# A layer with attention and routed experts: the high half of wi by converting DMA transfers, a router in two products a tile, and new orders on every engine

## The chip, the cores and the metric

The kernel runs on one core of a Trainium2 chip. The metric is the time of one execution on the device, in microseconds (us). The engines are TensorE (PE in the rows), VectorE (DVE), ScalarE (ACT), GpSimd (POOL) and SyncE (SP); SyncE here only issues DMA transfers.

## The reference

Input x has 8 sequences of 512 rows of 128 numbers. Each row is normalised to xn, and the result is x plus a cumulative attention of xn (which itself adds xn) plus a layer of experts on xn.

```python
xn = layernorm(x)
# attention
q, k, v = split(rms_norm(xn) @ w_qkv.T)
w  = exp(rms_norm(k))
y  = sigmoid(rms_norm(q)) * cumsum(w * v) / (cumsum(w) + 1e-06)
u, g = split(y @ w_swiglu.T)
attn = xn + (u * silu(g)) @ w_out.T
# experts: 8 experts, 2 chosen a row, 64 slots an expert in each group of 512 rows
probs = softmax(xg @ w_router)
priority = cumsum(one_hot(top_2(probs))) ...        # which slot a row gets
dispatch = one_hot(priority, 64); combine = probs * dispatch
h   = gelu(einsum(einsum(xg, dispatch), wi))        # wi: 8 x 128 x 512
ffn = einsum(einsum(h, wo), combine)                # wo: 8 x 512 x 128
return x + attn + ffn
```

The rows are taken in 8 groups; with 8 sequences of 512 rows a group is one sequence.

## The kernel before

The work goes in four pairs of sequences, n = 0 to 3; g = 0, 1 is the sequence in the pair and j = 0 to 3 the tile of 128 rows in it. The order of the work is written out by hand for each engine as a list of steps: `first_round` does the loads, the weights and the front of pair 0 (normalise, project, route, place), `middle_round(a)` for a = 1, 2, 3 does the back of pair a - 1 (dispatch, attention, experts, combine) with the front of pair a mixed in, and `last_round` does the back of pair 3. Engines wait for each other by semaphores. The eight PSUM banks are given to the steps by tables of numbers (`PROJ_B`, `TW_B`, `EIN_B` and so on), and a step that writes a bank first waits for the last reader of what stood there. `keep_clock(i)` are products of ones that keep TensorE working in the first round.

The steps that matter here, in the order of one pair:

- `load_x` (L239), `statistics` (L968) and `mean_var` (L977) on VectorE, `variance` (L1346) and `deviation` (L1353) on GpSimd, `normalise_x` (L989) on VectorE. GpSimd's `high_x` and `low_x` (L1382, L1387) split xn into an f16 high half and the f16 rest; `transpose_x` (L259) turns both by DMA into xnT. In the first round TensorE turns xn instead (`first_transpose`, L340).
- `project` (L418): q, k and v of a tile, three products of 384 columns (high x high, low x high, high x low). `copy_qkv` on ScalarE takes them out of PSUM; GpSimd's `mean_squares` and `rms` (L1401, L1407) give the scale; `exp_qk` (L796) on ScalarE; `weigh_v` (L1413) on GpSimd gives kv; `add_x` (L1395) adds x and xn, after which the next `load_x` may overwrite x.
- `route` (L381): the router's logits, for each of eight tiles three products of 8 columns into one bank. `copy_logits` (L999), `choose_first`, `choose_second` (L1003 to L1028) on VectorE; `counts_before` (L1424 to L1438) on GpSimd; `positions` (L431, L433) on TensorE; `count` (L1047), `slots` (L1056) and `place` (L1065) on VectorE write the one-hot matrix D, whose two halves are turned by DMA (`transpose_D`, L265); `softmax` (L1037 to L1042) on VectorE, `halves_p` on GpSimd.
- The back: `dispatch(n, g, m)` (L506) multiplies a half m of x with D; `copy_ein` (L828) on ScalarE; `turn_w`, `turn_eq`, `turn_kv` (L443, L465, L455) turn the exponentials and kv into PSUM, where VectorE's `sum_w` (L1078) and `sum_kv` (L1087) scan them; `gates` (L520); `expert_up` (L552), `gelu` (L838), `expert_down` (L576); `swiglu` (L485); `attention_out` (L591); `combine` (L609); `finish` and `store`.

The expert weights wi come as f32 and are used as an f16 high half and an f16 low half. Before, one transfer brings wi (L250), ScalarE rounds four of the eight experts to the high half (L766) and GpSimd the other four (L1341), in the first round, and VectorE's `rest_wi` (L962) takes the difference as the low half for all eight. `expert_up(0, e)` waits for its low half.

## Time and profile before

| | us |
|---|---|
| median of 3 runs | 165.52 (164.52 to 166.07) |
| profiled execution | 160.94 |
| its span, first to last instruction | 159.2 |
| TensorE busy | 146.4 (92% of the span) |
| VectorE busy | 135.2 (85%) |
| ScalarE busy | 119.0 (75%) |
| GpSimd busy | 84.8 (53%) |
| chain that ended last: TensorE, GpSimd, issue, DMA | 38%, 24%, 17%, 8% |

The profile is of one execution, which was 4.6 us shorter than the median of the runs. Busy shares are averages over the span: the first 26 us, in which no engine works without a break, and the rounds after them have to be read apart. A time line gives start and length of each instruction or run of equal instructions; the bracket behind it is how long the engine had been idle before, and who released it.

### The profile page before, as it was taken

The page shows a single profiled execution, that of the slowest core. Times are in us where ns is not written, and L with a number is a line of the kernel's source. Part 1 is how long each engine was busy: PE and PEld are TensorE (multiplying, and loading weights), DVE is VectorE, ACT ScalarE, POOL GpSimd, SP SyncE. Part 2 cuts the span into 40 slices and gives each one's busy share as a digit, 9 for nine tenths or more (in the row PEclk, how much of TensorE's full clock was granted, in tenths as well). Part 3 has the DMA queues.
Part 4 walks back from the last instruction along what each step waited for, and adds up shares of the span by engine and source line. Part 5 has one row for each costly group of instructions (what it writes and reads, how often), then busy time and mean ns, then how long its engine had stood idle before and what let it go on. Part 6 is the DMA issues. An engine that isn't in the chain of part 4 may idle for free.

```text
span 159.2 us, 5039 instructions
## 1 busy us (share of the span) xinstructions
PE 146.4 (92%) x1794; PEld 112.7 (71%) x1794; DVE 135.2 (85%) x340; ACT 119.0 (75%) x361; POOL 84.8 (53%) x130
## 2 busy tenths in 40 slices
PE   5769579989979999999999999999999999999993
PEld 1335224679767697796875886997776968997692
DVE  1777999999996989979999989899999887799543
ACT  3238999598738999996749999979399999993100
POOL 5399868924870299705850899128804995000000
PEclk9999959999999999999999999999999999999999
DMA  4899901990091007940060039900510098000004
GB/s 146 209 363 306 261 5 23 148 230 4 0 106 29 4 4 160 232 139 4 8 124 4 2 68 240 213 17 4 102 32 4 2 218 184 4 0 0 4 0 132
DMA packets 34520, 14.87 MB, mean 93 GB/s; under 512 B 23488, under 2 KB 32448, under 8 KB 34496
## 3 DMA queue, kind: packets, MB, share of 16 engines
q1 hardware_dynamic: 34496, 14.56, 40.5%
q8 instruction: 14, 0.23, 0.6%
q14 instruction: 10, 0.08, 0.2%
HBM read 6.69 MB, written 2.10 MB: 55 GB/s over the span
## 4 chain that ended last, share of the span: by engine, by line
PE 38%; POOL 24%; issue 17%; DMA 8%; DVE 6%; SPq 2%; ACT 2%; POOLq 1%; DVEq 0%; ACTq 0%
PE bank L576 10%; PE bank L418 6%; DMA xnT<-xh 5%; PE bank L485 4%; PE bank L552 4%; POOL rqk L1407 4%; PE bank L609 3%; POOL rstd L1353 3%; POOL xh L1387 3%; DMA xs<-in_L_attn_x_dram 3%; PE bank L591 3%; POOL res L1395 2%; PE bank L506 2%; SPq L265 2%; POOL kv L1413 2%
## 5 line engine op out<-in xcount | busy, mean ns | idle before, releaser
L576 PE MATMUL bank<-wo_sb,hid 128*64 128x128 f32 x512 | 31.5, 276 | 0.0
L576 PEld LDWEIGHTS bank<-wo_sb,hid 128*64 128x64 f32 x512 | 27.6, 137 | 2.6 <-issue 1.4
L778 ACT ACTIVATE sq<-bank 128x128 f32<-128x128 f32 x64 | 18.4, 320 | 8.5 <-PE bank L418 8.5
L552 PE MATMUL bank<-ein_hi,wi_hi 128*128 128x128 f16 x128 | 22.4, 219 | 0.7 <-ACT ein_lo L828 0.7
L552 PE MATMUL bank<-ein_lo,wi_hi 128*128 128x128 f16 x128 | 22.4, 219 | 0.0
L552 PE MATMUL bank<-ein_hi,wi_lo 128*128 128x128 f16 x128 | 22.4, 219 | 0.0
L418 PE MATMUL bank<-w_in,xnT 128*128 128x384 f16 x96 | 19.1, 332 | 2.3 <-DMA xnT<-xh 1.1
L838 ACT ACTIVATE hid<-bank 128x512 f32<-128x512 f32 x32 | 18.2, 597 | 3.8 <-PE bank L576 2.9
L796 ACT ACTIVATE eqw<-qkv,rqk 128x128 f32<-128x128 f32 x64 | 19.1, 389 | 0.0
L506 PE MATMUL bank<-D,xh 128*128 128x512 f16 x64 | 15.6, 379 | 0.4 <-DVE D L1065 0.4
L778 ACT ACTIVATION_READ_ACCUMULATOR sq<-bank 128x1 f32 x64 | 15.4, 250 | 0.0
L418 PEld LDWEIGHTS bank<-w_in,xnT 128*128 128x128 f16 x96 | 8.5, 98 | 9.7 <-issue 2.7
L552 PEld LDWEIGHTS bank<-ein_hi,wi_hi 128*128 128x128 f16 x128 | 12.5, 98 | 2.2 <-issue 1.0
L780 ACT ACTIVATE qkv<-bank 128x256 f32<-128x256 f32 x32 | 14.0, 436 | 0.0
L781 ACT ACTIVATE qkv<-bank,rms_xn 128x128 f32<-128x128 f32 x32 | 13.8, 430 | 0.0
L1407 POOL TENSOR_TENSOR rqk<-msq,minus_half 128x8 f32<-128x8 f32 x8 | 13.1, 1644 | 0.6
L362 PE MATMUL bank<-ones 128*128 128x512 f16 x28 | 10.7, 522 | 2.9 <-POOL rank_i L1326 1.9
L989 DVE TENSOR_SCALAR xn<-xs,mv,rstd 128x128 f32<-128x128 f32 x32 | 12.0, 448 | 1.2 <-POOL rstd L1353 1.2
L609 PE MATMUL bank<-eo_hi,DT 128*128 128x128 f16 x112 | 12.9, 219 | 0.0
L609 PE MATMUL bank<-eo_lo,DT 128*128 128x128 f16 x112 | 12.9, 219 | 0.0
L552 PEld LDWEIGHTS bank<-ein_hi,wi_lo 128*128 128x128 f16 x128 | 12.5, 98 | 0.5
L552 PEld LDWEIGHTS bank<-ein_lo,wi_hi 128*128 128x128 f16 x128 | 12.5, 98 | 0.0
(124 smaller groups left out, 373.7 us busy)
## 6 DMA issues: line engine op xcount, KB each, us to landing
xs<-in_L_attn_x_dram SPq DMA_DIRECT2D x8, 256.0 KB, 3.4
wi_sb<-in_L_ffn_wi_dram SPq DMA_DIRECT2D x1, 2048.0 KB, 10.5
out_dram<-out_sb SPq DMA_DIRECT2D x7, 256.0 KB, 2.7
wq_rows<-in_L_attn_w_qkv_dram SPq DMA_DIRECT2D x1, 192.0 KB, 3.7
ws_rows<-in_L_attn_w_swiglu_dram SPq DMA_DIRECT2D x1, 128.0 KB, 9.5
DT<-D SPq DMA_TRANSPOSE x8, 5.7
...
```

Source lines behind the costliest of these rows:

```text
L418: mm = pe.matmul(bank[PROJ_B[g][j]][:, 0:QKV], xnT[g][:, x_half, j * P:(j + 1) * P], w_in[:, w_half], start=(i == 0), stop=(i == 2))
L506: mm = pe.matmul(bank[EIN_B[g][m]][:], xh[:, g, m, j, :], D[:, g * J + j].rearrange("p e c -> p (e c)"), start=(j == 0), stop=(j == J - 1))
L552: mm = pe.matmul(bank[HID_B[e]][:, f], (wi_hi, wi_lo)[w_half][:, e, f], (ein_hi, ein_lo)[in_half][:, e].rearrange("p g c -> p (g c)"), sta ...
L576: mm = pe.matmul(bank[EO_B[ep]][a * C:(a + 1) * C, g * H:(g + 1) * H], hid[(2 * ep + a) % 4][:, k, g, :], wo_sb[:, 2 * ep + a, k, :], star ...
L609: mm = pe.matmul(bank[ACC_B[g]][:, j * P:(j + 1) * P], DT[:, g * J + j, ep, :], half[:, ep, g, :], start=False, stop=(ep == EP - 1 and i = ...
L778: nc.scalar.activation(sq[g][:, j, i], b[:, i * H:(i + 1) * H], ACT.Square, scale=float(H) ** -0.5, accum_out=ssq[g][:, j, i:i + 1])
L780: nc.scalar.activation(qkv[g][:, j, 0:2 * H], b[:, 0:2 * H], ACT.Copy)
L781: nc.scalar.activation(qkv[g][:, j, 2 * H:], b[:, 2 * H:QKV], ACT.Copy, scale=rms_xn[:, t:t + 1]).then_inc(qkv_read[g], 1)
L796: i = nc.scalar.activation(eqw[g][:, j, m], qkv[g][:, j, m * H:(m + 1) * H], ACT.Exp, scale=rqk[g][:, j, m:m + 1])
L838: nc.scalar.activation(hid[e % 4][:].rearrange("p k g c -> p (k g c)"), bank[HID_B[e]][:], ACT.Gelu_apprx_tanh).then_inc(hid_ready, 1)
L989: i = nc.vector.tensor_scalar(xn[:, t], xs[:, t], mv[:, t, 0:1], rstd[:, t:t + 1], ALU.subtract, ALU.mult)
L1407: nc.gpsimd.tensor_tensor(rqk[g][:].rearrange("p j n -> p (j n)"), msq[g][:].rearrange("p j n -> p (j n)"), minus_half[:], ALU.pow).then_i ...
```

## The change

The high half of wi is no longer rounded by ScalarE and GpSimd. GpSimd issues two transfers, four experts each, that read wi a second time and write it as f16; the first waits until w_qkv has landed. The f32 transfer is cut into the same two halves. VectorE's `rest_wi` waits for both transfers of its half and does six of the eight low halves; experts 2 and 4 are done by GpSimd at the end of its first round (the list `LOW_BY_POOL`).

`route` makes two products a tile instead of three: the high half of x with the router's high and low columns side by side (16 columns), and the low half of x with the high columns (8 columns) added to the first eight. `copy_logits` adds the two groups of eight columns.

w_qkv and the router's weights are loaded ahead of x, the gate's weights ahead of wi. The order of steps changes on all engines in all rounds, and with it the tables of banks and the waits that follow from them. In the first round `project` has a table of banks of its own.

SyncE, the transfers of the first round, before (xs is x, wq_rows w_qkv, ws_rows and wo_rows the gate's weights, DT the turned D):

```order
L239 DMA xs<-in_L_attn_x_dram 128x4x128 x2
L242 DMA wq_rows<-in_L_attn_w_qkv_dram 128x3x128
L243 DMA router<-in_L_ffn_w_router_dram 128x8
L250 DMA wi_sb<-in_L_ffn_wi_dram 128x8x512
L246 DMA ws_rows<-in_L_attn_w_swiglu_dram 128x2x128
L247 DMA wo_rows<-in_L_attn_w_out_dram 128x128
L253 DMA wo_sb<-in_L_ffn_wo_dram 128x32x128
```

and now:

```order
L248 DMA wq_rows<-in_L_attn_w_qkv_dram 128x3x128
L249 DMA router<-in_L_ffn_w_router_dram 128x8
L245 DMA xs<-in_L_attn_x_dram 128x4x128 x2
L252 DMA ws_rows<-in_L_attn_w_swiglu_dram 128x2x128
L253 DMA wo_rows<-in_L_attn_w_out_dram 128x128
L257 DMA wi_sb<-in_L_ffn_wi_dram 128x4x512 x2
L260 DMA wo_sb<-in_L_ffn_wo_dram 128x32x128
```

The two loads of x moved behind w_qkv and the router.

VectorE, from `count` to the first `sum_w` of round 1, before (counted and prio come from `count` and `slots`, D from `place`, wsum from `sum_w`):

```order
L1047 SCALAR_TENSOR_TENSOR counted<-bank,chosen 128x128
L1056 TENSOR_TENSOR prio<-counted 128x128
L962 TENSOR_TENSOR wi_lo<-wi_sb,wi_hi 128x512
L1065 TENSOR_TENSOR D<-prio,slot 128x2048 x2
L962 TENSOR_TENSOR wi_lo<-wi_sb,wi_hi 128x512
L1078 SCALAR_TENSOR_TENSOR wsum<-ones,bank 128x512
```

and now (esum, ersum and probs are the softmax):

```order
L1065 SCALAR_TENSOR_TENSOR counted<-bank,chosen 128x128
L980 TENSOR_TENSOR wi_lo<-wi_sb,wi_hi 128x512
L1074 TENSOR_TENSOR prio<-counted 128x128
L980 TENSOR_TENSOR wi_lo<-wi_sb,wi_hi 128x512
L1083 TENSOR_TENSOR D<-prio,slot 128x2048
L1055 TENSOR_REDUCE esum<-expd 128x8
L1057 RECIPROCAL ersum<-esum 128x8
L1060 TENSOR_TENSOR probs<-expd,ersum 128x64
L980 TENSOR_TENSOR wi_lo<-wi_sb,wi_hi 128x512
L1083 TENSOR_TENSOR D<-prio,slot 128x2048
L980 TENSOR_TENSOR wi_lo<-wi_sb,wi_hi 128x512
L1096 SCALAR_TENSOR_TENSOR wsum<-ones,bank 128x512
```

The two D, which stood together, now have the softmax and a low half between them, and two more low halves stand behind `count`; before, the softmax and five low halves stood ahead of it.

TensorE, the start of round 1, before (D,xh is `dispatch`, ident,eqw are `turn_w` and `turn_eq`, ident,kv is `turn_kv`, pcols,D the gates):

```order
L506 MATMUL bank<-D,xh 128x512 x4
L443 MATMUL bank<-ident,eqw 128x128 x4
L465 MATMUL bank<-ident,eqw 128x128 x4
L506 MATMUL bank<-D,xh 128x512 x4
L455 MATMUL bank<-ident,kv 128x128 x4
L443 MATMUL bank<-ident,eqw 128x128 x4
L506 MATMUL bank<-D,xh 128x512 x8
L465 MATMUL bank<-ident,eqw 128x128 x4
L520 MATMUL bank<-pcols,D 128x4 x32
```

and now:

```order
L525 MATMUL bank<-D,xh 128x512 x4
L460 MATMUL bank<-ident,eqw 128x128 x4
L525 MATMUL bank<-D,xh 128x512 x4
L484 MATMUL bank<-ident,eqw 128x128 x4
L525 MATMUL bank<-D,xh 128x512 x4
L460 MATMUL bank<-ident,eqw 128x128 x4
L470 MATMUL bank<-ident,kv 128x128 x4
L525 MATMUL bank<-D,xh 128x512 x4
L484 MATMUL bank<-ident,eqw 128x128 x4
L539 MATMUL bank<-pcols,D 128x4 x32
```

The first dispatch is now that of g = 0; the two of g = 1 stand in the third and fifth row, and the one in the fifth row waits for `sum_w` of g = 0, which the turn in the second row releases.

The diff, cut to what the next section speaks of:

```diff
-        TW_B, TKV_B, TQ_B = (1, 6), (2, 4), (4, 1)
+        TW_B, TKV_B, TQ_B = (5, 1), (0, 1), (7, 3)
...
-        EIN_B = ((7, 3), (0, 5))
+        EIN_B = ((4, 6), (2, 5))
...
+        WI_PART = (slice(0, E // 2), slice(E // 2, E))
+        LOW_BY_DVE, LOW_BY_POOL = (0, 1, 3, 5, 6, 7), (2, 4)
...
-            def load_wi():
-                sp.dma_start(wi_sb[:], wi.rearrange("e h f -> h e f")).then_inc(wi_in, 16)
+            def load_wi(k):
+                part = WI_PART[k]
+                sp.dma_start(wi_sb[:, part], wi[part].rearrange("e h f -> h e f")).then_inc(wi_in[k], 16)
...
             def middle_round(a):
                 b = a - 1
+                load_x(a, 0)
                 load_x(a, 1)
-                load_x(a, 0)
                 transpose_x(a, 0)
                 transpose_x(a, 1)
                 transpose_D(a, 1)
+                transpose_D(a, 0)
+                store(b, 0)
                 store(b, 1)
-                store(b, 0)
-                transpose_D(a, 0)
...
                 for t in range(GJ):
                     g, j = t // J, t % J
-                    for i, (x_half, w_half) in enumerate(HALVES):
-                        mm = pe.matmul(bank[LOGITS_B][:, t * E:(t + 1) * E], xnT[g][:, x_half, j * P:(j + 1) * P],
-                                       w_router16[:, w_half], start=(t == 0 and i == 0),
-                                       stop=(t == GJ - 1 and i == 2), skip_group_check=True)
+                    tile = slice(j * P, (j + 1) * P)
+                    pe.matmul(bank[LOGITS_B][:, 2 * t * E:2 * (t + 1) * E], xnT[g][:, 0, tile],
+                              w_router16[:].rearrange("p n e -> p (n e)"), start=(t == 0), stop=False,
+                              skip_group_check=True)
+                    mm = pe.matmul(bank[LOGITS_B][:, 2 * t * E:(2 * t + 1) * E], xnT[g][:, 1, tile], w_router16[:, 0],
+                                   start=False, stop=(t == GJ - 1), skip_group_check=True)
...
                 elif (g, m) == (1, 1):
-                    if n > 0:
-                        pe.wait_ge(qkv_read[1], nth(n, J, 2))
+                    pe.wait_ge(wsum_ready[0], n + 1)
...
                 project(0, 1, 1)
                 project(0, 0, 3)
+                project(0, 1, 2)
                 turn_w_gate()
-                project(0, 1, 2)
-                keep_clock(8)
+                positions(0)
                 project(0, 1, 3)
-                keep_clock(9)
-                positions(0)
...
                 project(a, 0, 0)
+                attention_out(b, 0)
                 project(a, 0, 1)
                 project(a, 0, 2)
-                attention_out(b, 0)
+                project(a, 0, 3)
                 route(a)
                 project(a, 1, 0)
-                project(a, 0, 3)
+                swiglu(b, 1)
                 project(a, 1, 1)
-                swiglu(b, 1)
+                expert_down(b, 3)
                 project(a, 1, 2)
-                expert_down(b, 3)
                 project(a, 1, 3)
                 positions(a)
...
             def rest_wi(e):
-                if e in WI_BY_POOL:
-                    dve.wait_ge(wi_hi_by_pool, WI_BY_POOL.index(e) + 1)
-                else:
-                    dve.wait_ge(wi_hi_ready, WI_BY_ACT.index(e) + 1)
+                dve.wait_ge(wi_in[e // (E // 2)], 16)
+                dve.wait_ge(wi_hi_in[e // (E // 2)], 16)
...
-                nc.vector.tensor_copy(logits[:].rearrange("p t e -> p (t e)"),
-                                      bank[LOGITS_B][:, 0:GJ * E]).then_inc(logits_ready, 1)
+                nc.vector.tensor_reduce(logits[:], bank[LOGITS_B][:, 0:GJ * 2 * E].rearrange("p (t n e) -> p t e n", n=2, e=E),
+                                        AX_X, ALU.add).then_inc(logits_ready, 1)
...
+            def load_wi_high(k):
+                if k == 0:
+                    pool.wait_ge(wq_in, 16)
+                part = WI_PART[k]
+                nc.gpsimd.dma_start(wi_hi[:, part], wi[part].rearrange("e h f -> h e f")).then_inc(wi_hi_in[k], 16)
...
             def first_round():
+                load_wi_high(0)
+                load_wi_high(1)
                 variance(0)
                 deviation(0)
                 square_of_xn(0)
                 rms_of_xn(0)
+                high_x(0, 0)
                 high_x(0, 1)
                 low_x(0, 1)
-                round_wi(2)
-                round_wi(4)
-                high_x(0, 0)
-                round_wi(5)
                 low_x(0, 0)
-                round_wi(7)
+                counts_before(0)
                 mean_squares(0, 0)
                 rms(0, 0)
-                counts_before(0)
                 mean_squares(0, 1)
                 rms(0, 1)
                 weigh_v(0, 0)
                 add_x(0)
                 halves_p(0)
+                rest_wi(2)
                 weigh_v(0, 1)
+                rest_wi(4)
```

On VectorE, in the middle rounds, `statistics` and `mean_var` now stand ahead of `mix(b, 0)`, and `normalise_x(a, 0)` and `normalise_x(a, 1)` have `eo_high(b, 0)`, `sum_kv(b, 1)` and `eo_low(b, 0)` between them.

## Rows read from the trace of the kernel before

**Rows 1.** Busy time of each engine in rounds 1 and 2, then granted clock, DMA share, GB/s

```profile
26.15:61.16 35.01, 33.24 (x438) 26.98 (x439) 32.26 (x80) 28.01 (x87) 21.02 (x29) 1.00 0.41 64
61.16:94.65 33.49, 33.16 (x441) 26.91 (x439) 31.04 (x81) 28.65 (x89) 19.80 (x29) 1.00 0.37 80
```

**Rows 2.** Time line of TensorE in round 1: start, length, idle time before and releaser

```profile
33.61 0.22 PE L552 MATMUL bank<-ein_hi,wi_hi 128*128 128x128 f16 x1 [0.69 <-ACT ein_lo L828]
...
47.83 1.64 PE L418 MATMUL bank<-w_in,xnT 128*128 128x384 f16 x9 [1.06 <-DMA xnT<-xh]
```

**Rows 3.** Time line of the first 13 us, all engines

```profile
0.79 1.00 SPq L239 DMA_DIRECT2D xs<-in_L_attn_x_dram  x2
...
1.84 0.50 SPq L242 DMA_DIRECT2D wq_rows<-in_L_attn_w_qkv_dram  x1
...
3.81 1.65 DVE L968 BATCH_NORM_STATS2 stats<-xs 128x6 f32<-128x128 f32 x8 [2.35 <-issue]
...
6.40 0.20 POOL L1346 TENSOR_SCALAR var_eps<-mv 128x8 f32<-128x8 f32 x1 [3.43 <-DVE mv L977]
...
11.26 0.62 POOL L1382 TENSOR_SCALAR xh<-xn 128x512 f16<-128x512 f32 x1
...
11.97 1.16 POOL L1387 TENSOR_TENSOR xh<-xn,xh 128x512 f16<-128x512 f32 x1
```

**Rows 4.** Time line from 13 to 32 us, VectorE, GpSimd and SyncE's queue

```profile
13.57 0.23 DVE L999 COPY logits<-bank 128x64 f32<-128x64 f32 x1 [0.93 <-PE bank L381]
...
18.70 0.23 DVE L1020 TENSOR_TENSOR chosen<-cand,top_rank 128x64 f16<-128x64 f32 x1
...
20.02 0.22 POOL L1424 TENSOR_SCALAR before<-chosen 128x32 f16<-128x32 f16 x1
...
22.43 0.56 POOL L1438 TENSOR_TENSOR before<-before,total 128x16 f16<-128x16 f16 x3
...
23.73 0.29 DVE L1047 SCALAR_TENSOR_TENSOR counted<-bank,chosen 128x128 f32<-128x128 f32 x1
...
24.26 0.69 DVE L962 TENSOR_TENSOR wi_lo<-wi_sb,wi_hi 128x512 f16<-128x512 f32 x1
24.88 2.35 DVE L1065 TENSOR_TENSOR D<-prio,slot 128x2048 f16<-128x2048 f16 x2
26.12 5.84 SPq L265 DMA_TRANSPOSE DT<-D  x2
...
27.15 1.76 DVE L962 TENSOR_TENSOR wi_lo<-wi_sb,wi_hi 128x512 f16<-128x512 f32 x1
28.83 1.21 DVE L1078 TENSOR_TENSOR_SCAN wsum<-ones,bank 128x512 f32<-128x512 f32 x1
```

**Rows 5.** Time line of the same steps in round 2

```profile
84.47 0.23 DVE L999 COPY logits<-bank 128x64 f32<-128x64 f32 x1
...
87.58 0.23 DVE L1020 TENSOR_TENSOR chosen<-cand,top_rank 128x64 f16<-128x64 f32 x1
...
87.90 0.22 POOL L1424 TENSOR_SCALAR before<-chosen 128x32 f16<-128x32 f16 x1 [6.11 <-DVE chosen L1020]
...
89.32 0.57 POOL L1438 TENSOR_TENSOR before<-before,total 128x16 f16<-128x16 f16 x3
...
90.02 0.22 PE L431 MATMUL bank<-chosen,earlier 128*128 128x128 f16 x1
```

**Rows 6.** Busy time by stretch, columns as in rows 1

```profile
8.00:12.00 4.00, 2.68 (x13) 1.24 (x12) 2.91 (x10) 1.19 (x2) 3.59 (x8) 1.00 1.03 362
20.50:22.00 1.50, 1.33 (x4) 0.53 (x5) 1.50 (x4) 1.50 (x10) 1.26 (x4) 0.50 0.00 0
```

**Rows 7.** Chain of work that ended last, in order of time: start, length, what

```profile
53.72 0.49 PE bank L418 x3
...
83.85 0.59 PE bank L381 x24
```

**Rows 8.** Time line of TensorE at the start of the last round

```profile
129.76 2.75 PE L506 MATMUL bank<-D,xh 128*128 128x512 f16 x12
...
134.47 0.22 PE L552 MATMUL bank<-ein_hi,wi_hi 128*128 128x128 f16 x1
```

342 lines of the change are left out of this document (179 added, 163 removed).

## The prediction

> **What bounds the kernel now.** I read the stretches of the rounds first, then TensorE's idle times in its time line, then the time line of the first 30 us on VectorE, GpSimd and SyncE, then the same steps in round 2, where little disturbs them.
>
> From 26.15 us on TensorE is the bound: round 1 takes 35.01 us with TensorE busy for 33.24, round 2 takes 33.49 with 33.16 [rows 1]. Only two idle times of any size stand there, both in round 1: 0.69 us for ScalarE's copy of ein_lo and 1.06 us for the transposed x [rows 2]. So the change can save in three places: the 26 us before TensorE's stream begins, these two waits, and TensorE's own work.
>
> In the first 26 us a chain across the engines sets the end. x is issued at 0.79 as the first transfer on SyncE's queue; VectorE's statistics start at 3.81, GpSimd's variance at 6.40 [rows 3]; the router's logits are copied at 13.57; the choice of the experts ends with the second "chosen" at 18.93; GpSimd counts what stands ahead of each row from 20.02 to 22.99; TensorE's positions follow, "counted" starts at 23.73, and the two D are written from 24.88 to 27.23 [rows 4]. Choice and count are slow here: from logits to chosen 5.36 us against 3.34 in round 2 (84.47 to 87.81), the count 2.97 against 1.99 (87.90 to 89.89) [rows 4, 5]. Where GpSimd and VectorE both read SBUF they slow each other: a low half of wi took 0.69 us at 24.26, but 1.76 at 27.15, beside GpSimd's kv [rows 4].
>
> In round 2 TensorE's positions start at 90.02, 0.13 after the count that they need [rows 5]. So the chain of route, choice, count and positions is there as long as TensorE's own work, and what TensorE saves behind route is not the round's.
>
> **The change part by part.** All sums go by the profiled execution, 160.94 us with a span of 159.2. The median of the runs shown is 165.52; I carry the difference of the sum over to it.
>
> *The head.* w_qkv and the router's weights now go ahead of x. x takes the places that began at 1.84, where w_qkv stood; it began at 0.79 [rows 3]. I take +1.05 for the variance (7.45), the normalised x and the logits. w_qkv itself is off the path on both sides.
>
> *GpSimd's two converting issues* stand ahead of its variance and wait for w_qkv, which should land near 3.5: x was there at 3.81 from the same place with more bytes. No row shows a DMA issued by GpSimd. The nearest are SyncE's: 0.50 us for w_qkv [rows 3], 5.84 for two transposes [rows 4]. At 0.50 each GpSimd is free at 4.5, at 2.92 each at 9.3, and the variance is due at 7.45: 0 to +1.9. I take 0, as an issue of plain rows is nearer to w_qkv's than to a transpose, and keep +1.9 for the range.
>
> *The transfers.* wi, 2.1 MB, is now read twice, the second time to be written as half the bytes. Its f32 loads start when x, w_qkv and the small weights (0.9 MB) are through, at some 6 us by my count; from 8 to 12 us the rows show 362 GB/s with the DMA engines full [rows 6]. So 4.2 MB take 11.6 us: the first halves of both are there by 12, the second by 17.6. VectorE asks for the first at 18.3 and for the second at 22.5 (below). Their cover is 6 and 5 us, wo's load behind them is used first in expert_down(0): nothing is charged. A converting transfer has no row, so by bounds: if each byte read costs twice a plain one, the second halves come at 23.4 (+1.0); at a quarter of the rate, on their own queue, at 29 (+6.6).
>
> *Choice and count.* route loses 8 of 24 products; the 24 take 0.59 us [rows 7], so 0.2 goes. The logits copy (0.23 [rows 5]) becomes a sum over twice the columns, between 0.23 and 0.5; I take 0.3. It starts at 13.57 + 1.05 - 0.2 = 14.4. GpSimd's halves of x start at 11.26 + 1.05 and are four operations, two of 0.62 and two of 1.16 [rows 3], with no wi between them, so they end at 15.9: the first 1.5 us of the choice still runs at the slow rate. That makes 3.9 us, chosen at 18.3, 0.6 earlier. The count now stands ahead of the rms on GpSimd and starts at once instead of 1.1 us later; VectorE's low halves run beside part of it, so I price it at 2.4, between 1.99 and 2.97. It ends at 20.75, positions are through at 21.4, "counted" starts at 21.45 instead of 23.73: 2.3 us gained.
>
> *What stands behind it on VectorE.* Before: counted, prio, a low half (0.69), two D (2.35), a low half (1.76), wsum (1.21), to 30.04 [rows 4]. Now one more low half stands ahead of the first D, and the softmax (three small operations, 0.7) and a low half between the two. D for g = 0 is ready at 21.45 + 0.6 + 2 x 0.69 + 1.2 = 24.6, that for g = 1 at 24.6 + 0.7 + 0.7 + 1.2 = 27.2, and wsum ends at 27.2 + 1.0 + 1.2 = 29.4: 0.6 earlier, not 2.3.
>
> *TensorE at the start of round 1.* It starts at 24.7, then waits twice: the second dispatch needs the D of g = 1 (27.2), and the third, dispatch(1, 1), now needs wsum, as its bank is the one that turn_w(0) wrote. From 29.45 on come two dispatches, three transposes and the gates; in the last round three dispatches (2.75), as many transposes and the gates go from 129.76 to 134.47 [rows 8], so 3.8 us: the first expert product at 33.3 against 33.61 [rows 2]. Of the 2.3 us 0.3 is left.
>
> *The rest of round 1.* The x of round 1 was held by SyncE's two D transposes, which kept its queue until 31.96 [rows 4]. Issued at 24.6 and 27.2, at the same 2.92 each, they are through at 30.5, where GpSimd's sum of x, for which the load waits too, also ends. So x lands 1.4 us earlier, its statistics stand ahead of mix, and the two normalisations are apart. By my walk down VectorE's row the transposed x of g = 0 comes with TensorE's arrival and that of g = 1 as it gets to route: the wait of 1.06 shrinks to about 0.6, and round 2 starts 0.7 earlier in all, the 0.3 above among it.
>
> *Rounds 2 and 3.* TensorE's work is 0.2 shorter. But route now stands behind one projection more (0.49 [rows 7]), so the logits come 0.3 later, the copy is 0.1 longer, and only 0.13 was spare. I take +0.2 a round, between -0.2 (the choice keeps up) and +0.5 (wsum also holds dispatch(1, 1)).
>
> *The last round* has the same work on TensorE in another order, and its waits come out within 0.3 of TensorE's arrival: 0. *ScalarE* loses four roundings of wi, but projection (1, 3) now stands behind positions, so the exponentials start about when they did: 0.
>
> Sum: -0.7 + 2 x 0.2 = -0.3 us, and 165.52 - 0.3 = 165.2.
>
> **The rivals.**
>
> *Faster: the backlog on VectorE melts.* If the low halves run at 0.69 undisturbed and the count in 1.99, "counted" is at 21.05, wsum at 28.7 and the first expert product at 32.5 (-1.1); the wait for the transposed x goes (-1.1), and the later rounds keep the 0.2 less 0.05 for the dispatch (-0.3): -2.5, so 163.0. For it: GpSimd's four roundings are gone, and its two low halves come after 30 us. Against it: kv still falls on a low half, and the D of g = 1 has to pass the softmax and a low half.
>
> *Slower: GpSimd is held by its converting issues.* Place: ahead of the variance. It decides from 2.0 us an issue on (3.5 + 2 x 2.0 = 7.5). At 2.92 all that follows is +1.9: 167.1. For it: each transfer has more rows than w_qkv. Against it: the nearer row is 0.50. The Trainium skill ("SBUF — State Buffer", section "SBUF: two separate sides") has VectorE and GpSimd lock a shared port pair for a whole instruction, so that GpSimd can't write the descriptors of its transfers while VectorE holds it. The trace agrees with the lock, as the low half at 1.76 beside kv shows; of descriptors no run here shows anything. By that rule the issues would be stretched if they reached into VectorE's normalising, and the time would lie nearer to this rival's.
>
> *Slower: the converting transfers crawl.* Place: the third low half on VectorE, rest_wi(5), ahead of the first D. It decides once the second half lands after 22.5. At half the rate 166.2, at a quarter 171.8. For it: the trace has no such queue. Against it: 5 us of cover.
>
> *Slower: the clock falls.* Between 20.5 and 22 us the granted clock was 0.50, the level of 1.2 GHz [rows 6], when TensorE had been waiting more than working. The two waits that I put at the start of round 1 are 2 us together; 3.5 us of its stream at that level cost 1.8: 167.
>
> **How the numbers follow.** A measurement here tells about 1%, 1.65 us, from no change. The forecast, 165.2 with a range of its own of 163.9 to 166.6, gets 0.43, all of it "same". Faster gets 0.30, at 162 to 163.8. The slower ones get 0.27: GpSimd's issues 0.12, the transfers 0.10, the clock 0.05. The range, 162.0 to 168.4, leaves out the slow end of the transfers and a little of the fast end.
>
> **What would show it.** Right: the variance at 7.4, chosen at 18.3, counted at 21.5, the two D at 24.6 and 27.2, waits of TensorE ahead of the second and third dispatch, the first expert product within 0.5 us of 33.3, rounds 2 and 3 of 33.5 to 33.8. Wrong: a variance after 8.5, or VectorE waiting for a DMA ahead of a low half (then the slower rivals), or no wait at the start of round 1 and rounds of 33.3 (then the faster).

## The result and the profile after

The changed kernel takes 165.43 us (median of 20 runs, 164.72 to 168.97), the kernel before 164.42 (20 runs, 161.13 to 168.86). The ratio is 1.0253, with an interval of 1.0215 to 1.0291: slower by 2.5%. (The kernel before scatters over 8 us, so the two medians lie nearer to each other than the ratio, which sets only undisturbed runs against each other.) The forecast was no change. The profiled executions, 165.46 against 160.94, differ by 4.5 us, and it is this difference that the rows below are asked about.

First the stretches, cut as in [rows 1] at the first dispatch of each round: busy time of PE, PEld, DVE, ACT and POOL, granted clock, DMA share, GB/s, of the kernel after.

```profile
25.75:63.77 38.02, 33.48 (x430) 26.52 (x431) 33.92 (x85) 29.82 (x92) 23.48 (x31) 1.00 0.34 59
63.77:98.36 34.59, 33.57 (x434) 26.47 (x432) 30.11 (x81) 28.73 (x89) 19.21 (x29) 1.00 0.36 78
98.36:132.82 34.46, 33.31 (x433) 26.50 (x431) 30.13 (x81) 28.83 (x89) 19.21 (x29) 1.00 0.43 78
```

The head got 0.40 us shorter (25.75 against 26.15). Round 1 takes 38.02 against 35.01 (+3.01), round 2 34.59 against 33.49 (+1.10) [rows 1], round 3 34.46 against 33.38 (+1.08), the last stretch 30.88 against 31.17 (-0.29). TensorE is busy 0.15 to 0.41 us longer a round; the rest of what was added is idle time. The time line of TensorE has it, in rows that end with the idle time and its releaser:

```profile
22.55 0.22 PE L444 MATMUL bank<-chosen,earlier 128*128 128x128 f16 x1 [2.01 <-POOL before L1461]
25.75 1.04 PE L525 MATMUL bank<-D,xh 128*128 128x512 f16 x4 [0.70 <-DVE D L1083]
27.66 0.66 PE L460 MATMUL bank<-ident,eqw 128*128 128x128 f32 x4 [0.88 <-ACT eqw L821]
31.01 1.02 PE L525 MATMUL bank<-D,xh 128*128 128x512 f16 x4 [1.39 <-DVE wsum L1096]
45.78 1.97 PE L598 MATMUL bank<-wo_sb,hid 128*64 128x128 f32 x32 [0.34 <-DVE eo_lo L1192]
50.37 0.66 PE L431 MATMUL bank<-w_in,xnT 128*128 128x384 f16 x3 [1.84 <-DMA xnT<-xh]
81.76 0.44 PE L598 MATMUL bank<-wo_sb,hid 128*64 128x128 f32 x4 [0.53 <-DVE eo_lo L1192]
119.42 0.66 PE L431 MATMUL bank<-w_in,xnT 128*128 128x384 f16 x3 [0.95 <-DMA xnT<-xh]
```

Where before had 0.69 and 1.06 us in round 1 [rows 2], there are now waits of 0.88, 1.39, 0.34 and 1.84. From the time line of the other engines, the steps that the prediction names:

```profile
4.04 1.74 POOL L1359 DMA_DIRECT2D wi_hi<-in_L_ffn_wi_dram  x2 [1.07 <-DMA wq_rows<-in_L_attn_w_qkv_dram]
...
7.65 0.20 POOL L1369 TENSOR_SCALAR var_eps<-mv 128x8 f32<-128x8 f32 x1 [1.87 <-DVE mv L995]
...
16.27 0.29 DVE L1017 TENSOR_REDUCE logits<-bank 128x64 f32<-128x128 f32 x1 [1.18 <-PE bank L392]
...
19.24 0.22 DVE L1038 TENSOR_TENSOR chosen<-cand,top_rank 128x64 f16<-128x64 f32 x1
...
22.86 0.29 DVE L1065 SCALAR_TENSOR_TENSOR counted<-bank,chosen 128x128 f32<-128x128 f32 x1 [0.83 <-PE bank L446]
...
26.83 1.22 DVE L1083 TENSOR_TENSOR D<-prio,slot 128x2048 f16<-128x2048 f16 x1
27.97 1.76 DVE L980 TENSOR_TENSOR wi_lo<-wi_sb,wi_hi 128x512 f16<-128x512 f32 x1
...
25.04 4.91 ACT L821 ACTIVATE eqw<-qkv,rqk 128x128 f32<-128x128 f32 x16
...
29.14 2.80 POOL L1418 TENSOR_TENSOR res<-xs,xn 128x1024 f32<-128x1024 f32 x1
...
32.01 1.72 SPq L245 DMA_DIRECT2D xs<-in_L_attn_x_dram  x2
...
35.36 1.65 DVE L1133 TENSOR_TENSOR ya<-kvsum,rden 128x512 f32<-128x512 f32 x1
...
37.53 1.63 DVE L986 BATCH_NORM_STATS2 stats<-xs 128x6 f32<-128x128 f32 x8
...
45.58 4.35 SPq L266 DMA_TRANSPOSE xnT<-xh  x2
```

Both converting issues are done at 5.78 and the variance starts at 7.65, as forecast (7.45). Then the logits come at 16.27 instead of 14.4, and the steps behind them are late by 0.9 to 1.6 us.

### The profile page after: what moved, and what is told of

The parts are those of the page before. It is cut to its first block, busy times and chain, and to the rows that moved or that the text cites. A ratio compares the mean times of both kernels' runs of the same rounds, so it can differ in the third digit from the quotient of the medians.

```text
span 163.7 us, 4981 instructions
## 1 busy us (share of the span) xinstructions
PE 146.6 (90%) x1762; PEld 111.9 (68%) x1762; DVE 129.7 (79%) x338; ACT 117.4 (72%) x357; POOL 84.4 (52%) x130
## 3 DMA queue, kind: packets, MB, share of 16 engines
q0 software_dynamic: 1056, 1.05, 3.8%
## 4 chain that ended last, share of the span: by engine, by line
POOL 30%; PE 30%; issue 20%; DMA 9%; DVE 8%; POOLq 1%; DVEq 0%; SPq 0%
DMA xnT<-xh 7%; POOL rqk L1430 6%; PE bank L598 5%; POOL rstd L1376 4%; PE bank L431 4%; POOL kv L1436 4%; PE bank L574 3%; PE bank L637 3%; PE bank L613 3%; POOL res L1418 3%; POOL xh L1410 2%; PE bank L525 2%; POOL wi_lo L1364 2%; POOL before L1461 2%; DMA wq_rows<-in_L_attn_w_qkv_dram 2%
## 5 line engine op out<-in xcount | busy, mean ns | idle before, releaser
L525 PE MATMUL bank<-D,xh 128*128 128x512 f16 x64 | 16.3, 379 | 2.3 <-DVE wsum L1096 1.4
L802 ACT ACTIVATION_READ_ACCUMULATOR sq<-bank 128x1 f32 x64 | 14.9, 241 | 0.0
L1096 DVE TENSOR_TENSOR_SCAN wsum<-ones,bank 128x512 f32<-128x512 f32 x8 | 9.8, 1219 | 5.7 <-PE bank L460 5.6
L1447 POOL TENSOR_SCALAR before<-chosen 128x32 f16<-128x32 f16 x4 | 1.2, 309 | 22.3 <-DVE chosen L1038 22.3
## 6 DMA issues: line engine op xcount, KB each, us to landing
wi_hi<-in_L_ffn_wi_dram POOLq DMA_DIRECT2D x2, 512.0 KB, 14.1
```

The costliest lines, as they stand in the source:

```text
L525: mm = pe.matmul(bank[EIN_B[g][m]][:], xh[:, g, m, j, :], D[:, g * J + j].rearrange("p e c -> p (e c)"), start=(j == 0), stop=(j == J - 1))
L802: nc.scalar.activation(sq[g][:, j, i], b[:, i * H:(i + 1) * H], ACT.Square, scale=float(H) ** -0.5, accum_out=ssq[g][:, j, i:i + 1])
```

## The experiments

Two theories were set against each other first: that the converting transfers or GpSimd's issues of them cost the time, or that the new orders do. From e9 on there was a third, which the first eight runs brought up: loads of TensorE's own program that fall into the transposes of x.

**Each part alone.** e1 is the kernel before with the converting transfers alone (the roundings go, wi is loaded in two halves; the diff is cut to the issue):

```diff
+            def load_wi_high(k):
+                if k == 0:
+                    pool.wait_ge(wq_in, 16)
+                part = WI_PART[k]
+                nc.gpsimd.dma_start(wi_hi[:, part], wi[part].rearrange("e h f -> h e f")).then_inc(wi_hi_in[k], 16)
```

> The kernel before with one part of the change: wi's high half by two converting transfers issued by GpSimd behind w_qkv, wi loaded in two halves, the eight roundings on ScalarE and GpSimd gone; all low halves stay on VectorE and every order stays. Theory (the loss is made by the new orders, not by the transfers): GpSimd's roundings no longer run beside the choice, so the second chosen starts 0.5 to 1.5 us earlier than 18.70; the second halves are there before VectorE asks for the fifth low half; first expert product between 32.5 and 33.7 (33.61 before), span 158.0 to 159.3 (159.2 before). Rival (the transfers cost the time): VectorE waits for a DMA ahead of a low half or TensorE for wo, first expert product at 34.5 or later, span 160.5 or more.

169.12 us, ratio 1.0448 (1.0372 to 1.0523). GpSimd's time line in e1:

```profile
6.23 1.75 POOL L1334 DMA_DIRECT2D wi_hi<-in_L_ffn_wi_dram  x2 [3.25 <-DMA wq_rows<-in_L_attn_w_qkv_dram]
8.04 0.20 POOL L1339 TENSOR_SCALAR var_eps<-mv 128x8 f32<-128x8 f32 x1
```

In the old order w_qkv lands behind x, at 6.2; the issues that wait for it hold GpSimd until 7.98, and the variance starts at 8.04 instead of 6.40 [rows 3]. This is the predicted rival "GpSimd is held", true in this order and not in the changed kernel's. The granted clock was 0.50 from 12.0 to 18.8 us, and "counted" came at 27.47. So the transfers need w_qkv ahead of x; how much of the loss is the clock's, the run doesn't tell apart. No wait for a transfer was seen.

e2 is the kernel before with the router in two products and the summing copy of the logits:

```diff
-                    for i, (x_half, w_half) in enumerate(HALVES):
...
+                    pe.matmul(bank[LOGITS_B][:, 2 * t * E:2 * (t + 1) * E], xnT[g][:, 0, tile],
+                              w_router16[:].rearrange("p n e -> p (n e)"), start=(t == 0), stop=False,
```

> The kernel before with one part of the change: the router in two products a tile instead of three, the logits copied as a sum over two columns. Theory: 0.2 us less on TensorE in each of three rounds, 0.07 us more for the logits, which nothing waits for in rounds 2 and 3: span 158.5 to 159.2, ratio 0.995 to 1.000. Rival (the longer copy sits on the path through choice and count, and positions are waited for): each round 0.1 to 0.3 longer, span 159.5 to 160.

166.9 us, 1.0137 (0.9927 to 1.0347): inconclusive by its interval. But 16 products took 0.40 us where 24 took 0.61, and yet the transposed x was waited for by 1.27 us in round 1 and, new, by 1.60 in round 3: a change that only takes products away came with transfers that were late. In each of the two rounds a load of the kind treated below fell into it.

e11 is the changed kernel with ScalarE and GpSimd rounding wi again (`load_wi_high` out, `round_wi` of experts 0, 1, 3, 6 on ScalarE and 2, 4, 5, 7 on GpSimd), all orders kept:

> The changed kernel without the converting transfers: wi's high half is rounded again, four parts by ScalarE and four by GpSimd, at about the places of before; everything else stays. Theory (in the changed order of the head the transfers take away 2.7 us of ScalarE and as much of GpSimd, and cost no engine anything): the exponentials on ScalarE start 1.5 to 2.7 us later than 25.04, the first expert product at 36.0 to 37.5 instead of 34.85, span 165 to 166.5. Rival (the transfers delay the small weights and x, and crowd the DMA engines: 290 GB/s at full engines against 362): without them x's statistics and w_gate come earlier, first expert product at 34.0 to 35.0, span 162.8 to 163.8.

167.47 us, 1.0251 (1.0178 to 1.0324). TensorE's row in e11:

```profile
29.24 1.11 PE L462 MATMUL bank<-ident,eqw 128*128 128x128 f32 x4 [1.98 <-ACT eqw L827]
```

Without the transfers the exponentials come later (the wait of 1.98 was 0.88), and the gates of round 1 stand at 35.49 against 34.05. That these 1.4 us are what the transfers gain is not shown: in e11 the granted clock was 0.50 from 28.8 to 32.2, and products there took longer (1.11 for four turns, 0.66 in the changed kernel). By ratio (1.0251 for 1.0253) and by median (167.47 for 165.43) the kernel is no faster without them: the transfers are not the loss.

e10 puts VectorE's order of the middle rounds of before into the changed kernel:

```diff
                 denominator(b, 0)
-                sum_w(b, 1)
                 sum_kv(b, 0)
+                sum_w(b, 1)
...
-                softmax(a)
```

> The changed kernel with VectorE's order of the middle rounds as it was before (TensorE, ScalarE, GpSimd and SyncE keep the new orders and the first and last round stay). Theory (VectorE's order makes the transposed x late: the second sum of w waits for TensorE ahead of everything, the two normalisations are apart): first projection of the rounds 0.5 to 1.5 us earlier against the gates, rounds 33.8 to 34.9, span 161.0 to 162.5. Rival (the new orders of the engines fit each other, the old one on one engine makes new waits): span 163.7 or more.

183.04 us, ratio 1.1158 (1.107 to 1.1247). TensorE's time line of round 1 in e10:

```profile
44.63 0.22 PE L574 MATMUL bank<-ein_hi,wi_hi 128*128 128x128 f16 x1 [1.65 <-ACT hid L862]
...
49.72 0.22 PE L574 MATMUL bank<-ein_hi,wi_hi 128*128 128x128 f16 x1 [1.07 <-DVE kvsum L1105]
...
53.81 2.05 PE L613 MATMUL bank<-w_back,s 128*128 128x128 f32 x8 [2.77 <-DVE eo_lo L1192]
```

The orders of the engines fit one another; one engine's can't be put back alone, so this tells nothing of what the new order costs.

**The head.** e16 loads x ahead of w_qkv again:

```diff
-                load_w_in()
                 load_x(0, 1)
                 load_x(0, 0)
+                load_w_in()
```

> The changed kernel with x loaded ahead of w_qkv and the router again; GpSimd's converting transfers still wait for w_qkv. Theory (x behind w_qkv costs the head about 1 us, but is what lets GpSimd issue its transfers ahead of the variance): statistics 0.8 to 1.0 us earlier, w_qkv 1.0 to 2.5 us later, so that the two issues (1.74 us) end between 6.5 and 8.0 and the variance (7.65) gains 0 to 0.5 or loses 0.4; first gates within 0.6 us of 34.05, span 163.2 to 164.3. Rival (x alone sets the head): variance at 6.5 to 6.8, first gates at 33.0 to 33.2, span 162.6 to 162.9.

165.42 us, 1.0271 (1.0182 to 1.036): the same. GpSimd's time line in e16:

```profile
6.02 1.75 POOL L1359 DMA_DIRECT2D wi_hi<-in_L_ffn_wi_dram  x2 [3.04 <-DMA wq_rows<-in_L_attn_w_qkv_dram]
7.83 0.20 POOL L1369 TENSOR_SCALAR var_eps<-mv 128x8 f32<-128x8 f32 x1
```

The statistics start 0.9 earlier (3.95) and the issues give it back: the variance is at 7.83. The price of 1.05 us for x's later load is what this order pays in any case. (The gates of round 1 came at 33.09 instead of 34.05 all the same: TensorE's pace rose earlier, which is treated below e14.)

e4 takes three groups of keep-clock products (products of ones that nothing uses) away, from between the first transposes and the first projection:

```diff
                 first_transpose(0)
-                keep_clock(6)
                 first_transpose(1)
-                keep_clock(7)
-                keep_clock(8)
                 project(0, 0, 0)
```

> The changed kernel without the three groups of keep-clock products (6, 7 and 8, two products each) that stand between the first transposes and the first projection. Theory (they are on the path from x to the logits): logits copied at 14.4 to 15.2 instead of 16.27, chosen 1 to 1.8 us earlier, counted at 21.2 to 22.0 instead of 22.86; of this 0.5 to 1.3 reaches the first expert product (34.85), as VectorE's low halves stand between; span 162.3 to 163.2. Rival 1 (the logits wait for the transposed x on VectorE and ScalarE, the products only fill): logits within 0.3 us of 16.27, span within 0.3 of 163.7. Rival 2 (they hold the clock): the granted clock falls to 0.5 for some stretch in the first 25 us and the span grows past 163.7.

166.26 us, 1.0221 (1.0087 to 1.0354): no gain. TensorE's time line in e4:

```profile
14.67 3.04 PE L431 MATMUL bank<-w_in,xnT 128*128 128x384 f16 x9
...
17.50 1.06 PE L368 MATMUL bank<-ones 128*128 128x512 f16 x2
...
27.61 0.66 PE L460 MATMUL bank<-ident,eqw 128*128 128x128 f32 x4 [1.79 <-ACT eqw L818]
```

The logits came 1.4 us earlier (14.85): the products do stand in their way. But now nine projections took 3.04 us where nine took 1.64 in [rows 2], as TensorE kept its slow pace until 18.7 us (treated below e14); ScalarE's exponentials started as late as before (24.98 against 25.04) and turn_w(0) waited 1.79 for them. The first expert product came 0.67 earlier, and round 1 took it back.

**The starts of the rounds and VectorE's order.** e3 puts the dispatch that waits for wsum behind the next two steps, and ScalarE's copies in that order:

```diff
                 turn_eq(b, 0)
-                dispatch(b, 1, 1)
                 turn_w(b, 1)
...
                 dispatch(b, 0, 1)
+                dispatch(b, 1, 1)
```

> The changed kernel with dispatch(b, 1, 1), whose bank waits for wsum, two places later on TensorE in the middle rounds: behind turn_w(b, 1), turn_kv(b, 0) and dispatch(b, 0, 1); the two copies of ein change places with it. Theory (that wait holds up turn_w(b, 1), by it VectorE's second wsum, and by that the statistics and the transposed x): the wait of 1.39 at the start of round 1 goes, first expert product at 33.5 to 34.0 instead of 34.85; in each round VectorE's wait ahead of the second wsum (0.85) goes and the wait for the transposed x shrinks by 0.3 to 0.85; span 160.5 to 162.0 instead of 163.7. Rival (the loss lies elsewhere: in eo_lo, in the count, in transposes that land late of themselves): first expert product earlier, but the next round starts within 0.3 us of where it did, span 163.0 to 163.7.

165.54 us, 1.0232 (1.0123 to 1.0341). The wait for wsum (1.39) went, and 0.36 for an exponential came; the first expert product stood at 34.70 instead of 34.85, and the first projection of round 1 at 50.42 instead of 50.37. The theory fell: behind that wait stand others.

e5, e6 and e7 each move one step of the middle rounds: eo_low(b, 0) ahead of sum_kv(b, 1); the statistics ahead of first_mix and denominator(b, 1); route ahead of projection (0, 3).

```diff
                 eo_high(b, 0)
-                sum_kv(b, 1)
                 eo_low(b, 0)
+                sum_kv(b, 1)
```

> The changed kernel with eo_low(b, 0) ahead of sum_kv(b, 1) on VectorE in the middle rounds. Theory (after the run with the later dispatch: what TensorE gains ahead of the transposed x it waits for there): TensorE's wait for eo_lo ahead of expert_down(b, 2) (0.34, 0.53 and under 0.1 in rounds 1 to 3) goes, the wait for the transposed x grows by as much in rounds 1 and 3; only round 2 keeps some 0.3: span 163.2 to 163.8 (163.7). Rival (these waits are a loss of their own): span 162.4 to 162.9.

164.04 us, 1.0102 (1.003 to 1.0173). The waits for eo_lo are gone, and a new one of 1.17 for the transposed x came in round 2. But the first of the two DMA transposes of x also landed after 3.4 us in round 1 and 3.2 in round 3, instead of 4.7 and 4.3, so the gain can't be put down to the order alone.

```diff
                 den_by_inverse(b, 0)
-                first_mix(b, 0)
-                denominator(b, 1)
                 statistics(a, 0)
                 statistics(a, 1)
                 mean_var(a)
+                first_mix(b, 0)
+                denominator(b, 1)
```

> The changed kernel with the statistics of the next x and mean_var ahead of first_mix(b, 0) and denominator(b, 1) on VectorE in the middle rounds. Theory (the transposed x is late because VectorE reaches the statistics late in round 1, 37.53 against 35.69 before, behind two products that GpSimd's low halves stretch): statistics of round 1 at 35.6 to 36.3, the first projection of round 1 (50.37) 1.0 to 1.8 earlier; rounds 2 and 3 gain at most 0.3, as x itself lands there; span 162.0 to 162.9 instead of 163.7. Rival (y comes late for swiglu(b, 0) and TensorE waits there instead, or the variance is stretched on GpSimd): round 2 starts within 0.3 us of where it did, span 163.3 to 164.0.

166.36 us, 1.0246 (1.0149 to 1.0343): no gain in all. From gates to gates round 1 took 34.19 us, 1.58 less than in the changed kernel; rounds 2 and 3 gave it back, as TensorE waited 1.82 for hid at 80.81 and 1.51 for the transposed x in round 3.

```diff
-                project(a, 0, 3)
                 route(a)
+                project(a, 0, 3)
```

> The changed kernel with route(a) ahead of project(a, 0, 3) in the middle rounds, as it was before. Theory (route behind one projection more makes TensorE wait for the count at positions, 0.26 a round): logits 0.49 earlier, that wait goes, the second softmax of the projections comes no earlier; 0.2 to 0.3 a round, span 162.8 to 163.2. Rival 1 (route waits for the transposed x of g = 1 and holds the projection behind it): a wait of TensorE at route, span 163.6 to 164.5. Rival 2 (ScalarE, not the count, is late at the turn of a round): the 0.26 moves to the dispatches, span 163.5 to 163.7.

166.1 us, 1.0224 (1.0139 to 1.0308): no gain; route now waited 0.64 for the second transposed x. Then the edits of e3, e5, e6 and e7 together:

> The changed kernel with four places of its orders changed at once: the later dispatch(b, 1, 1), eo_low(b, 0) ahead of sum_kv(b, 1), the statistics ahead of first_mix(b, 0), and route(a) ahead of project(a, 0, 3). Theory (several late things stand one behind the other, so that each alone gives little): 1.5 to 3.0 us in all, span 160.7 to 162.2, ratio to the kernel before 1.005 to 1.018. Rival (the loss is made in the first 25 us, by head and transfers, and the rounds only carry it): span 163.0 to 163.7, ratio 1.022 to 1.026.

163.6 us, 1.0102 (1.0024 to 1.018), no more than e5 alone; here too the first transpose landed earlier in rounds 1 and 3 (3.3 and 3.5 us). No order alone or with others came back to before.

**Loads of the program.** What sorted the runs was not the step that was moved. The profile's list of queues has one named "instruction": 14 packets, 0.23 MB, 16 KB each. In some rounds one of them moves in the midst of the two DMA transposes of x. So e9 adds 40 products of 4 columns, into a bank that is free, before positions(0), and moves every later load of TensorE's program to another place:

```diff
                 turn_w_gate()
+                pe.wait_ge(qkv_read[1], nth(0, J, 0))
+                for _ in range(40):
+                    pe.matmul(bank[3][:, 0:4], ones16[:], ones16[:, 0:4], start=True, stop=True)
                 positions(0)
```

> The changed kernel with 40 very small products on TensorE (4 columns each, into a bank that nothing reads) in its wait ahead of the first positions (2.01 us idle there). Theory (the transposed x of rounds 1 and 3 lands late because a 16 KB piece of instructions, of the 14 that queue q8 brings, is loaded in the middle of the transpose: at 47.5 and 116.3, with landings of 3.9 and 3.7 us against 3.0 in round 2 where none falls; the pieces are TensorE's, so 80 instructions more ahead of them bring each load some 2.3 us earlier in the program): the loads fall ahead of the transposes, landings of 3.0 to 3.2 in rounds 1 and 3, the waits of 1.84 and 0.95 for the transposed x shrink by 0.9 to 1.3 each, span 161.3 to 162.3 instead of 163.7. Rival (the load only happens to fall there, or it isn't TensorE's): landings and waits as before, span 163.5 to 164.5.

163.71 us (12 runs), 1.0054 (0.9991 to 1.0118): about 1% less than the changed kernel's 165.43, for 40 products more. (The two ratios lie 2% apart, but each has other runs of the kernel before under it.) The DMA view around the transposes of round 1, 5 us in 40 slices (busy tenths, GB/s), then a queue, then issues with the time to landing, after:

```profile
DMA  0000000002999999999990000000000300289999
GB/s 0 0 0 0 0 0 0 0 0 59 209 221 219 203 223 201 332 201 172 78 6 0 0 0 4 6 10 8 10 10 10 46 0 0 45 184 209 229 209 217
...
q8 instruction: 1, 0.02, 1.3%
...
xnT<-xh SPq DMA_TRANSPOSE x2, 3.9
```

and in e9:

```profile
DMA  0000000002999999999710000000000000299999
GB/s 0 0 0 0 0 0 0 0 0 45 209 225 217 211 221 213 197 205 195 142 19 0 0 0 0 0 0 0 0 0 0 0 0 0 51 215 223 213 217 223
...
xnT<-xh SPq DMA_TRANSPOSE x2, 3.0
```

With the load (the slice of 332 GB/s has its bytes) the first transpose doesn't end: it trickles at 4 to 10 GB/s for 1 us more and closes with a burst of 46. Without it, nothing moves there. The view gives the median of the two landings: the first transpose took 4.7 us instead of 3.0, the second 3.1 and 3.0. From one round's gates to the next, e9 takes 34.37, 35.35 and 32.99 us against 35.77, 34.57 and 34.07: 1.40 and 1.08 less in rounds 1 and 3, where the load left the transpose, and 0.78 more in round 2, where one now fell into it (its first transpose landed after 4.8 us). The sign follows the load in all three rounds.

Over the 60 pairs of all profiled executions, the first of the pair lands after 3.0 to 3.1 us where no such load starts between its issue and its landing (29 pairs), and after 4.0 to 5.3 where one starts 0.8 to 2.6 us behind the issue (20). In nine the load starts within 0.45 us of the issue: then the issue itself takes 1.7 to 2.3 us instead of 1.2, and the landing comes at 3.2 to 4.4. (In the two pairs that are left, one load started just ahead of the issue and one late, and the first landed after 3.0 and 3.1.) The kernel before has one too, in round 1 (4.4 us for the first), and its wait of 1.06 [rows 2] goes with it:

> The kernel before with 18 very small products on TensorE ahead of its eighth keep-clock group, and nothing else. Theory (its own wait of 1.06 us for the transposed x in round 1 is a load of instructions too): the load falls 1 to 2 us earlier, landing of the transposes of round 1 at 3.0 to 3.3 instead of 4.0, round 1 at 33.6 to 34.1 instead of 34.86, span 157.9 to 158.7 (159.2), ratio 0.990 to 0.998. Rival 1 (x itself is late there): wait and span as before. Rival 2 (the load of round 2 moves into the second transpose): round 2 at 34 or more, span 159 to 160.

e13 is the kernel before with 18 such products ahead of keep_clock(8). It took 165.29 us, with no ratio, and its profiled execution lost time in the head, so the total is inconclusive. Inside it the pair of round 1 landed in 3.0 us and gates to gates took 33.74 us against 34.86 in before: 1.12 less. Round 3, where no load delayed a transpose, took 34.64 against 33.33, with a wait of 1.45 for y: rounds also differ by other waits. So the change went, in the profiled executions, from one such load to two.

e14 adds 64 small products instead of 40, to look for a place without any:

> The changed kernel with 64 instead of 40 of the small products. Theory: every load of 16 KB in rounds 1 to 3 stays clear of the transposes, round 1 at 34.2 to 34.6, round 2 at 34.3 to 34.7 (35.35 with 40 products, 34.57 without), round 3 at 32.9 to 33.4; span 161.0 to 161.8 instead of 163.7, ratio 1.006 to 1.012; what is left to the kernel before, some 2 to 2.5 us, is then made at the start of round 1 and at eo_lo, positions and the dispatches. Rival (a load falls into a transpose again): the round concerned 0.7 to 1.4 longer, with a landing of 3.6 or more.

164.02 us, 1.0187 (1.0117 to 1.0257), 0.3 us over e9 by the medians. The load moved into round 2 again (the first transpose landed after 4.0 us, and TensorE waited 0.93). Rounds 1 to 3 took 34.38, 34.46 and 33.84 us: round 2 with its load no longer than in the changed kernel without one, and round 3, free of loads in both, 0.85 longer than in e9. So a load delays the transpose by 1.0 to 2.3 us, but what that costs the round depends on what else waits there. Its profiled execution, at 162.65 some 1.4 us under its median, shows something else. TensorE's time line in the head, after:

```profile
10.93 1.09 PE L344 MATMUL bank<-ident,xn 128*128 128x128 f32 x4 [0.72 <-DVE xn L1007]
11.81 1.06 PE L368 MATMUL bank<-ones 128*128 128x512 f16 x2
12.67 1.06 PE L344 MATMUL bank<-ident,xn 128*128 128x128 f32 x4
13.52 1.84 PE L368 MATMUL bank<-ones 128*128 128x512 f16 x4
```

and in e14, whose head is the same up to there:

```profile
10.69 0.63 PE L344 MATMUL bank<-ident,xn 128*128 128x128 f32 x4 [1.56 <-DVE xn L1010]
11.16 0.59 PE L368 MATMUL bank<-ones 128*128 128x512 f16 x2
11.71 0.63 PE L344 MATMUL bank<-ident,xn 128*128 128x128 f32 x4
12.18 1.03 PE L368 MATMUL bank<-ones 128*128 128x512 f16 x4
```

The same products take half as long. VectorE's time line in e14 then stands where the forecast put it:

```profile
14.49 0.29 DVE L1020 TENSOR_REDUCE logits<-bank 128x64 f32<-128x128 f32 x1 [0.79 <-PE bank L392]
...
21.50 0.29 DVE L1068 SCALAR_TENSOR_TENSOR counted<-bank,chosen 128x128 f32<-128x128 f32 x1 [1.63 <-PE bank L446]
```

(14.4 and 21.45 were forecast). The first dispatch is at 24.39 instead of 25.75: 1.36 us are TensorE's pace in the head. Both waits at the start of round 1 are there too:

```profile
26.76 1.04 PE L525 MATMUL bank<-D,xh 128*128 128x512 f16 x4 [0.57 <-DVE D L1086]
...
29.66 1.02 PE L525 MATMUL bank<-D,xh 128*128 128x512 f16 x4 [1.43 <-DVE wsum L1099]
```

The slow pace is the common case: of the 15 profiled executions with the new orders, 12 ran TensorE's first transposes at it. Eleven of them had the logits at 15.8 to 17.7 us, and e4, without the products, at 14.85; e14, e15 and e16, at the fast pace, had them at 14.5 to 14.9. Of the five with the old orders, e13 ran both transposes at the slow pace and e1 one; whether the new orders bring it on, no run tests.

The orders were tried again with the loads moved by 64 products: all four edits (e15), those of e3 and e5 (e17), and e17 with route earlier and the two normalisations side by side, to bring the second transpose nearer to the first (e18).

> The kernel of the four places (later dispatch(b, 1, 1), eo_low(b, 0) ahead of sum_kv(b, 1), statistics ahead of first_mix(b, 0), route ahead of project(a, 0, 3)) with the 64 small products. Theory (without stalls the orders decide: the waits for eo_lo and wsum go, route waits for the second transpose): 0.3 to 1.0 us less than the changed kernel with the 64 products alone, span 160.3 to 161.3. Rival (route's wait for the second transpose gives it back): equal within 0.3 us or more.

164.76 us, 1.0183 (1.0026 to 1.0341). Only one load touched a transpose, at the issue in round 2, and it landed after 3.5 us; the head ran at the fast pace. The profiled span is 160.7, still longer than before's 159.2. Route waited 0.34 to 0.75 a round and the turned exponentials 0.6.

> The changed kernel with the 64 small products, the later dispatch(b, 1, 1) and eo_low(b, 0) ahead of sum_kv(b, 1); route and the statistics stay where the change put them. Theory (these two orders are what is left): first gates 0.8 to 1.0 us earlier than with the products alone (32.69 there), rounds 33.7 to 34.3, span 159.0 to 160.2. Rival (the transposed x bounds the rounds whatever stands ahead of it): rounds 34.3 to 34.9, span 160.3 to 161.

163.89 us, 1.0184 (1.0113 to 1.0255). The head ran at the slow pace, and the transposed x was still waited for by 1.01 in round 1, though no load fell into its transpose.

```diff
                 normalise_x(a, 0)
+                normalise_x(a, 1)
                 eo_high(b, 0)
```

> As the run before, with the two normalisations of x side by side on VectorE again and route(a) ahead of project(a, 0, 3). Theory (the second normalisation behind eo_high, eo_low and sum_kv brings the second transposed x 1.0 us later): the second transpose starts moving 3.25 us after the first is issued instead of 4.25, route doesn't wait, rounds 33.4 to 34.0, span 158.4 to 159.6. Rival (GpSimd's halves and VectorE's second normalisation slow each other, and eo_low comes late for expert_down(b, 2)): waits for eo_lo of 0.5 or more, rounds 34.3 or more.

166.0 us, 1.0322 (1.024 to 1.0404). The second transpose did come nearer (issued 2.04 us behind the first in round 1, 3.24 in e17), but eo_lo was waited for by 1.98, 0.54 and 1.55 us: the rival was right.

**A faster version.** e12 is the kernel before with the router in two products, as in e2, and 24 small products ahead of keep_clock(8), to move the loads out of the transposes:

```diff
                 project(0, 1, 2)
+                for _ in range(24):
+                    pe.matmul(bank[1][:, 0:4], ones16[:], ones16[:, 0:4], start=True, stop=True)
                 keep_clock(8)
```

> The kernel before with the router in two products a tile, and 24 very small products on TensorE (4 columns each, into a bank that nothing reads) ahead of its eighth keep-clock group. Theory (the router's two products alone cost time only because 16 instructions fewer a round bring a load of TensorE's instructions into the transpose of round 3: TensorE waited 1.60 us there in that run, 0 in the kernel before): with the 48 instructions put back ahead, no load of 16 KB falls into the transpose of round 3, and perhaps none into that of round 1; round 3 of 33.1 to 33.4, round 1 of 33.8 to 34.9, span 157.8 to 159.3. Rival (the two products themselves are slower): round 3 of 34.3 or more, span 160 or more.

162.03 us (159.75 to 164.44), ratio 0.9838 (0.9741 to 0.9936): faster than the kernel before, by how much is open; the changed kernel was not run beside it. The pairs landed in 3.2 (a load at the first issue), 3.0 and 3.0 us, against 4.3, 3.0 and 4.0 in e2. How much of it is the router and how much the place of the loads, its one profile, with a granted clock of 0.50 from 20.4 to 23.9 and from 37.5 to 40.9 us, doesn't tell.

## Why the prediction was wrong

It forecast -0.3 us and +4.5 came: 3.3 up to the start of round 2 (63.77 where 61.16 - 0.7 was forecast), 1.8 in rounds 2 and 3 (+2.2 instead of +0.4), -0.3 in the last.

*The head: one step failed.* Right were the price of x's later load (7.65 for 7.45), GpSimd's issues at no cost (two in 1.74 where 0.50 each was taken, but free at 5.78, ahead of the variance), the choice (19.46 - 16.27 = 3.2 us, even shorter than the 3.9, as GpSimd's halves of x were through at 16.07, ahead of the late logits) and the transfers: no low half waited over 0.17 us for one, though the DMA engines, still full, now moved 290 GB/s instead of 362 [rows 6] and a converting transfer landed 14.1 us after its issue. What failed is "it starts at 13.57 + 1.05 - 0.2 = 14.4" for the logits. The new order puts three groups of keep-clock products between the transposes and the first projection, and the sum gave them nothing. At 0.21 us a product e14 shows them hidden; at 0.43, as in the profiled execution of after, the logits come at 16.27 and the first dispatch 1.36 later. e4 shows the same from the other side: at the slow pace, without them, the logits come at 14.85. The count, priced at 2.4, took 2.9 (19.55 to 22.45). Of the two waits at the start of round 1, the third dispatch's for wsum was foreseen in place and cause (1.39). The second dispatch's for D stands in e14 (0.57); in after a wait that was not foreseen covers it: 0.88 for ScalarE's exponentials, which were charged at nothing and started at 25.04 instead of 23.71. (The 0.70 stands ahead of the first dispatch.) The first expert product is at 34.85 for 33.3; in e14, at the other pace, at 33.50.

*The rest of round 1: the step that failed most.* "So x lands 1.4 us earlier" rested on GpSimd's sum of x ending at 30.5. It ended at 31.94, and x was issued at 32.01, as late as before (32.05). Its statistics then stood behind ya, which took 1.65 us beside GpSimd's low half where it takes 0.68 otherwise, and began at 37.53 (before 35.69). The transposes were issued at 45.58 instead of 43.37, a load of TensorE's program stopped them, and "the wait of 1.06 shrinks to about 0.6" became 1.84. In e9, without the load, round 1 is 1.40 shorter, so the larger part of that wait is the load's. The late statistics count as well: in e6, which moved them ahead, they started 1.3 us behind the gates instead of 3.5, and round 1 was 1.58 shorter with a load still in its transpose.

*Rounds 2 and 3: the term of 0.2 a round was mis-sized.* It measured 1.1 each. The saving of 0.2 on the router was right (0.40 us for 0.61). Against it stand eo_lo (0.53 in round 2, since eo_low(b, 0) now stands behind sum_kv(b, 1)), positions (some 0.26 a round: route stands behind one projection more and has one fewer between it and positions), the dispatches' waits (0.26 to 0.36), and in round 3 a load inside the transposes, which e9 prices at 1.08.

*What it adds up to,* in the profiled executions. Two loads inside transposes (1.4 and 1.08) where before had one (1.12): a net 1.4 us. The pace of the head: 1.36. The rest, 1.8, is a remainder; by the gates, 0.7 of it lies ahead of round 1, 0.6 in round 1 and 1.1 in round 2, and 0.6 comes back behind. That loads cost time is shown by e9 and e13, their size only roughly, as e14's rounds 2 and 3 don't bear the same price. The second is shown by e14, which came upon the other pace by chance, and by e4. For the third, e3, e6 and e7 found no single step that carries it through to the end, e5's gain is mixed with that of its loads, and e15, with one load at the edge of a transpose, the fast head and a span still 1.5 us over before's, shows that some stays: which of its waits would go in a better order is open.

*The rivals.* GpSimd held by its issues: not here (5.78 against 7.5), but it is what e1 and e16 show. Crawling transfers: refuted; no low half waited for one, and without them e11 is no faster. The clock: it did not fall in the two waits of round 1, where this rival was placed, but it rose late, at 15.2 us, and cost 1.36. The backlog on VectorE did not melt: a low half beside GpSimd still took 1.76 (27.97), as before [rows 4].
